# A DeltaNet language-model tower on one core: two sets of V transposes move into the levels, K transposes and projections change places

## The chip, the cores and the metric

One core of a Trainium2 chip runs the whole program. The metric is the device time in microseconds (us), from the start of the program to its end; the median of three executions is compared. Times inside one execution come from the hardware profiler.

## The reference

The model is one layer of a small language model over 16 sequences of 256 tokens with 256 features: an embedding, an attention of the gated DeltaNet kind, and a mixture of 8 experts. Nearly all of the time goes into the attention:

```python
q = _short_conv(x @ Wq, conv_q).reshape(b, t, h, d)
k = _short_conv(x @ Wk, conv_k).reshape(b, t, nh, h, d).transpose(0, 1, 3, 2, 4)
v = _short_conv(x @ Wv, conv_v).reshape(b, t, nh, h, dv).transpose(0, 1, 3, 2, 4)
beta = 2.0 * jax.nn.sigmoid(x @ Wb).reshape(b, t, nh, h).transpose(0, 1, 3, 2)
g = -jnp.exp(A_log) * jax.nn.softplus(x @ Wa + dt_bias)
q = _l2norm(q) * d ** (-0.5)
k = _l2norm(k)
def step(S, inp):
    qt, kt, vt, bt, gt = inp
    S = S * jnp.exp(gt)[..., None, None]
    for i in range(nh):
        ki, vi, bi = (kt[:, :, i], vt[:, :, i], bt[:, :, i])
        kS = jnp.einsum('bhd,bhde->bhe', ki, S)
        S = S + bi[..., None, None] * (ki[..., None] * (vi - kS)[:, :, None, :])
    o = jnp.einsum('bhd,bhde->bhe', qt, S)
    return (S, o)
```

There are 8 heads of size 128 and 3 key/value pairs per token (`nh`). The short convolution takes 4 tokens and ends in a silu. The output is normed, gated with silu(x @ Wg) and projected by Wo.

## The kernel before

The recurrence is computed in chunks of 32 tokens, which with 3 pairs per token are 96 rows. One *body* handles one chunk of one head for all 16 sequences; 8 heads by 8 chunks make 64 bodies. They run in a hardware loop of 32 turns with two bodies each; `u` is 0 in the first body of a turn and 1 in the second. Each engine has its own program with that loop, and semaphores order them. There is no scheduler: the order of the lines of each engine's program is the order of its instructions.

Body `it` solves the triangular system of its chunk, and prepares chunk `it + 2` by the way. On TensorE it runs:

- the *head*: `grams` (16 products of the keys of chunk it + 1, four to each of four PSUM banks, which VectorE's `system` turns into the matrix `up`), then the items of the list `PRE`;
- three *levels* that invert the triangular matrices from blocks of 12 to 96. In each level there is a *first product* (L618, 16 small matmuls into the banks `wa_` and `wb_`), which VectorE masks into `p2` (L957, "the mask"), then a *second product* (L632, from the masked result), which VectorE subtracts (L969). Levels 0 and 1 end in a *turn*: 16 transposes (L642) that ScalarE copies out (L773). After the first product stand the items of `SLOTS[lev][0]`, and after the second those of `SLOTS[lev][1]`;
- the *tail*: products with the state (L649), with the inverse (L660), the outputs (L669), the update of the state (L675, which VectorE adds up in L991), and a product for the norm (L679).

An *item* is a piece of independent work that passes through one of two PSUM banks `pj`, which alternate from item to item. There are 18 in a body:

- `c 0` to `c 6`: a projection (L560) of chunk it + 2, of V, V, V, K, K, K and Q. ScalarE copies it (L710) and multiplies it by a tap (L711); VectorE's `conv` does the three other taps (L813);
- `vn 0` to `vn 3`: four transposes each (L564) of V of this chunk, which ScalarE scales into `xs` (L723, four instructions);
- `kn 0` to `kn 3`: the same for K into `kd` (L719);
- `d` and `s`: products of the decay (L552, L554), of which ScalarE takes exponentials (L696, L699, L704);
- `g`: the gate projection (L560 with `w_g`), with a silu on ScalarE (L714).

Before TensorE starts item k, ScalarE must have finished item k - 2, which had the same bank:

```python
if not (isinstance(k, int) and k < 2):
    pe.wait_ge(S["item_out"], k - 1)
```

ScalarE takes the items in the same order. In the head it also does `root`, a square root for the system of the next chunk. Its functions lie in tables; a change of the table is an instruction of its own (ACT_TABLE_LOAD). Who needs an item: the mask and the products of the levels need none of them. VectorE's `conv(0)` needs c 0 and stands ahead of the mask of level 0, `conv(1)` and `conv(2)` stand in level 0, `conv(3)` and `conv(4)` in level 1, the last two behind the levels. VectorE asks for vn 3, and thus for all V sets, behind the levels, and the state's update there needs all K sets.

The lists and the indices that are worked out from them (`place`, `STREAM.index`) are the same for TensorE, ScalarE, VectorE, GpSimd and SyncE (SP).

Of the kernel before, what the change touches and what calls it, by code (L numbers as in the profile page):

```python
# [35 lines left out]
TRASH = E * CAP  # L36

ORDER = [4, 5, 6, 0, 1, 2, 3]
PRE = [("c", 0), ("vn", 0), ("c", 1), ("vn", 1), ("c", 2), ("vn", 2), ("c", 3), ("vn", 3)]
SLOTS = [([("c", 4), ("kn", 0)], [("c", 5), ("kn", 1)]),  # L40
         ([("c", 6), ("kn", 2)], [("kn", 3)]),
         ([("d", 0), ("s", 0)], [("g", 0)])]
STREAM = PRE + [s for a, b in SLOTS for s in a + b]
FIRST = [("c", k) for k in range(TT)] + [("d", 0), ("s", 0)]
NF, NS = len(FIRST), len(STREAM)
# [345 lines left out]
def attention(nc, t, head, ident, o_dram, sem):  # L391

    with ExitStack() as ctx:
# [56 lines left out]
        def lo_hi(ap3, lev, half):  # L450

            w = BASE << lev
            return ap3.rearrange("p b (m two w) -> p b m two w", two=2, w=w)[:, :, :, half, :]

        def pairs(eng, body):

            with eng.Fori(0, IT // 2) as i:
                for u in range(2):
                    body(i * 2 + u, u)
# [83 lines left out]
        def _(pe):  # L543
# [43 lines left out]
            def body(it, u):  # L587
# [3 lines left out]
                def stream(items):  # L591
                    for kind, a in items:
                        if kind == "c" and a == 0:

                            pe.wait_ge(S["w"], ((it + 2) // NC_ + 1) * 16)
                        if kind == "g":
                            pe.wait_ge(S["wg"], (it // NC_ + 1) * 16)
                        item(kind, a, base + k[0], it + 2, it, u)
                        k[0] += 1
# [3 lines left out]
                for g in grams(it + 1, 1 - u):  # L603
                    if g == 2:
                        pe.wait_ge(S["rt"], it + 1)
                    elif g < 2:
                        pe.wait_ge(S["state"], it * 4 + 3 + g)
                stream(PRE)
                pe.wait_ge(S["zl"], 16 * NQ * (it + 1))
                pe.wait_ge(S["up"], 4 * (it + 2))  # L610
                for lev in range(LEVELS):
                    last = lev == LEVELS - 1
                    for g in range(2):
# [6 lines left out]
                        mm.then_inc(S["p2"], 1)  # L620
                    stream(SLOTS[lev][0])
                    for g in range(2):
# [11 lines left out]
                        mm.then_inc(S["zn"], 1)  # L634
                    stream(SLOTS[lev][1])
                    if not last:
# [46 lines left out]
        @block.scalar  # L683
        def _(act):
            k_parity = [0]

            def item(kind, a, k, n, it, u):

                bank = pj[:, k_parity[0] % 2, :]
                k_parity[0] += 1  # L690
                act.wait_ge(S["item"], k + 1)
                if kind == "d":
                    if not (isinstance(n, int) and n == 0):
                        act.wait_ge(S["up"], 4 * n)
                        act.wait_ge(S["upq"], n)
                    act.activation(edx[0:R, :, 0:R].rearrange("p b (c i) -> p b c i", i=NH),  # L696
                                   bank[0:R, :].rearrange("p (b c) -> p b c", b=B).unsqueeze(3).to_broadcast(
                                       [R, B, C, NH]), ACT.Exp)
                    ins = act.activation(edx[:, :, R:], bank.rearrange("p (b c) -> p b c", b=B), ACT.Exp,  # L699
                                         bias=t["start"][:, bass.ds(n, 1)])  # L700
                elif kind == "s":
                    if not (isinstance(n, int) and n < 2):
                        act.wait_ge(S["sdec"], n - 1)
                    ins = act.activation(sdn[:, u if it is not None else n, :], bank[:, 0:B], ACT.Exp)  # L704
                elif kind == "c":
                    if a == 0:
                        act.wait_ge(S["halo"], n + 1)
                        act.wait_ge(S["wc"], 16 if it is None else ((it + 2) // NC_ + 1) * 16)
                    tile = ORDER[a]
                    act.copy(raw[:, tile, :, CS - 1:], bank)  # L710
                    ins = act.mul(cv[:, tile, :, :], bank, cw[:, tile, CS - 1:CS])  # L711
                elif kind == "g":
                    act.wait_ge(S["og"], it + 1)
                    ins = act.activation(gate[:, :], bank, ACT.Silu)  # L714
                elif kind == "kn":

                    for j in range(4):
                        b = 4 * a + j
                        ins = act.mul(kd[:, b, :], bank[0:R, j * HD:(j + 1) * HD], sm[:, u, 3, b:b + 1])  # L719
                else:  # L720
                    for j in range(4):
                        b = 4 * a + j
                        ins = act.mul(xs[0:R, b, :], bank[0:R, j * HD:(j + 1) * HD], sm[:, u, 4, b:b + 1])  # L723
                ins.then_inc(S["item_out"], 1)

            def silu(pos, n, v):
                tile = ORDER[pos]
                act.wait_ge(S["conv"], n * NCV + (CS - 1) * (pos + 1))
                if tile < QT:
                    dst = kq[:, v, :, tile:R:NH]  # L730
                elif tile == QT:
                    dst = kq[:, v, :, R:]
                else:
                    dst = vq[:, v, :, tile - QT - 1::NH]
                act.activation(dst, cv[:, tile, :, :], ACT.Silu).then_inc(S["silu"], 1)

            def root(n, v):
                act.wait_ge(S["small"], NSM * n + 4)
                act.activation(sm[:, v, 4, :], sm[:, v, 0, :], ACT.Sqrt).then_inc(S["sn"], 1)

            for n in range(2):
                for k, (kind, a) in enumerate(FIRST):
                    item(kind, a, n * NF + k, n, None, None)
                for pos in range(TT):
                    silu(pos, n, n)
                if n == 0:
                    root(0, 0)

            def body(it, u):
                base = it * NS + N0  # L750
                k = [0]

                def stream(items):
                    for kind, a in items:
                        item(kind, a, base + k[0], it + 2, it, u)
                        k[0] += 1

                act.wait_ge(S["small"], NSM * (it + 1))
                act.wait_ge(S["sn"], it + 1)
                stream(PRE[0:4])  # L760
                root(it + 1, 1 - u)
                stream(PRE[4:])
                for lev in range(LEVELS):
                    stream(SLOTS[lev][0])
                    stream(SLOTS[lev][1])
                    if lev < LEVELS - 1:
                        w = BASE << lev
                        for g in range(2):

                            act.wait_ge(S["ytt"], NY * it + 2 * lev + g + 1)  # L770
                            src = GT[g][0:R, :, :].rearrange("p k (j r) -> p (k j) r", r=P)[:, :, 0:R].rearrange(
                                "p j (m two w) -> p j m two w", two=2, w=w)
                            act.copy(lo_hi(yt, lev, 1)[:, 8 * g:8 * g + 8], src[:, :, :, 1, :]).then_inc(S["y"], 1)  # L773
                for g in range(4):
                    act.wait_ge(S["ks"], 4 * it + g + 1)
                    act.copy(xs[R:, 4 * g:4 * g + 4, :], KSB[g][R:, :]).then_inc(S["qs"], 1)
                silu(0, it + 2, u)
                silu(1, it + 2, u)
                for g in range(4):
                    act.wait_ge(S["x"], 4 * it + g + 1)  # L780
                    act.copy(xs[0:R, 4 * g:4 * g + 4, :], XB[g][0:R, :]).then_inc(S["xo"], 1)
                silu(2, it + 2, u)
                silu(3, it + 2, u)
                act.wait_ge(S["o"], it + 1)
                act.activation(osq[:, :], o_ps, ACT.Square).then_inc(S["osq"], 1)
                silu(4, it + 2, u)
                silu(5, it + 2, u)
                act.wait_ge(S["qsq"], 2 * it + 1)
                silu(6, it + 2, u)
                act.wait_ge(S["rms"], it + 1)  # L790
                act.activation(rt[:, :], rms_ps, ACT.Sqrt, bias=t["eps_rms"][:, :]).then_inc(S["rt"], 1)  # L791

            pairs(act, body)

        @block.vector
# [766 lines left out]
```

## Time and profile before

| | us |
|---|---|
| median of three runs (5131.98 to 5154.44) | 5143.55 |
| the profiled execution | 5157.11 |
| its span | 5155.4 |
| TensorE busy (share of the span) | 4654.1 (90%) |
| VectorE busy | 3419.7 (66%) |
| ScalarE busy | 2537.3 (49%) |
| GpSimd busy | 835.7 (16%) |

The mean granted clock of TensorE was 0.892 of its full speed. The embedding ends and the first body begins about 190 us after the start, and the bodies last until some 4540 us; the experts follow.

How to read what follows: in a timeline each row gives the start, the time over all instructions that the row merges, the engine, the line, the operation, output and inputs, and how many there were. A number in square brackets is the idle time of the engine ahead of the row, and what ended it.
### The profile page before, as it was taken

The page shows a single profiled execution, that of the slowest core. Times are in us where ns is not written, and L with a number is a line of the kernel's source. Part 1 is how long each engine was busy: PE and PEld are TensorE (multiplying, and loading weights), DVE is VectorE, ACT ScalarE, POOL GpSimd, SP SyncE. Part 2 cuts the span into 40 slices and gives each one's busy share as a digit, 9 for nine tenths or more (in the row PEclk, how much of TensorE's full clock was granted, in tenths as well). Part 3 has the DMA queues.
Part 4 walks back from the last instruction along what each step waited for, and adds up shares of the span by engine and source line. Part 5 has one row for each costly group of instructions (what it writes and reads, how often), then busy time and mean ns, then how long its engine had stood idle before and what let it go on. Part 6 is the DMA issues. An engine that isn't in the chain of part 4 may idle for free. (4 is left out here: it accounts for less than half of the span.)

```text
span 5155.4 us, 90127 instructions
## 1 busy us (share of the span) xinstructions
PE 4654.1 (90%) x31444; PEld 3765.5 (73%) x31444; DVE 3419.7 (66%) x7646; ACT 2537.3 (49%) x5151; POOL 835.7 (16%) x649
## 2 busy tenths in 40 slices
PE   2799999999999999999999999999999999987994
PEld 1577777777777777777777777777777777775773
DVE  5776777777777777777777777777677777743011
ACT  2555555555555555555555555555555555532220
POOL 3111111111111111111111111111111111112002
PEclk8888988989998899888888999888899888988997
DMA  3000100000001000010000000100010000144222
GB/s 126 8 12 12 19 14 13 12 17 14 13 13 19 13 13 11 12 19 11 13 12 19 14 13 13 18 14 11 11 20 14 12 12 11 20 128 135 89 83 78
DMA packets 543206, 142.42 MB, mean 28 GB/s; under 512 B 466672, under 2 KB 527600, under 8 KB 542160
## 3 DMA queue, kind: packets, MB, share of 16 engines
q1 hardware_dynamic: 531792, 116.47, 11.2%
q0 software_dynamic: 4608, 12.59, 0.7%
q8 instruction: 328, 5.37, 0.4%
q10 hardware_dynamic: 6272, 6.29, 0.3%
q14 instruction: 206, 1.69, 0.1%
HBM read 78.56 MB, written 56.32 MB: 26 GB/s over the span
## 5 line engine op out<-in xcount | busy, mean ns | idle before, releaser
L813 DVE SCALAR_TENSOR_TENSOR cv<-raw,cw,cv 128x512 f32<-128x512 f32 x1386 | 1132.8, 822 | 34.0 <-ACT cv L711 1.4
L560 PE MATMUL pj<-xnT,w_h 128*128 (+1 forms) x1848 | 923.9, 624 | 223.6 <-ACT cv L711 218.6
L710 ACT COPY raw<-pj 128x512 f32<-128x512 f32 x462 | 273.2, 591 | 914.1 <-PE pj L560 827.6
L560 PEld LDWEIGHTS pj<-xnT,w_h 128*128 128x128 f32 x1848 | 321.0, 193 | 507.7 <-ACT cv L711 273.4
L1009 POOL TENSOR_TENSOR edx<-edx,qmask 96x512 f32<-96x512 f32 x66 | 83.1, 1259 | 1602.0 <-ACT sdn L704 1602.0
L719 ACT ACTIVATE kd<-pj,sm 96x128 f32<-96x128 f32 x1024 | 287.7, 365 | 87.7 <-PE pj L564 87.7
L981 DVE SCALAR_TENSOR_TENSOR xs<-tb,sm,xs 96x128 f32<-96x128 f32 x512 | 137.9, 339 | 280.1 <-PE tb L649 280.1
L711 ACT ACTIVATE cv<-pj,cw 128x512 f32<-128x512 f32 x462 | 317.2, 687 | 0.0
L1016 POOL TENSOR_TENSOR og<-rt,gate 128x512 f32<-128x512 f32 x65 | 105.1, 1617 | 1274.1 <-DVE rt L822 1274.1
L618 PE MATMUL wb_<-zy,up 96*96 96x48 f32 x3072 | 292.4, 248 | 0.0
L723 ACT ACTIVATE xs<-pj,sm 96x128 f32<-96x128 f32 x1024 | 287.0, 366 | 0.0
L618 PE MATMUL wa_<-zy,up 96*96 96x48 f32 x3072 | 284.7, 246 | 0.0
L618 PEld LDWEIGHTS wa_<-zy,up 96*96 96x96 f32 x3072 | 277.8, 165 | 0.0
L618 PEld LDWEIGHTS wb_<-zy,up 96*96 96x96 f32 x3072 | 276.5, 165 | 0.0
L669 PE MATMUL ta<-up,xs 128*128 128x32 f32 x2048 | 244.0, 279 | 0.0
L669 PEld LDWEIGHTS ta<-up,xs 128*128 128x128 f32 x2048 | 243.0, 198 | 0.0
L560 PE MATMUL pj<-xnT,w_g 128*128 x256 | 236.6, 1079 | 5.6 <-ACT sdn L704 5.3
L564 PEld LDWEIGHTS pj<-ident,vq 128*96 128x96 f32 x1024 | 125.9, 131 | 150.3 <-issue 149.9
L820 DVE RECIPROCAL rt<-rt 128x512 f32<-128x512 f32 x65 | 217.2, 3342 | 0.5 <-ACT rt L791 0.5
L969 DVE TENSOR_TENSOR zy<-zy,wb_ 96x384 f32<-96x384 f32 x192 | 105.6, 550 | 167.4 <-PE wb_ L632 167.4
L957 DVE TENSOR_TENSOR p<-wa_,lmask 96x384 f32<-96x384 f32 x192 | 105.8, 551 | 161.4 <-PE wa_ L618 161.3
L649 PEld LDWEIGHTS tb<-state,kq 128*128 128x128 f32 x1024 | 165.0, 242 | 63.3 <-issue 63.3
(262 smaller groups left out, 9702.6 us busy)
## 6 DMA issues: line engine op xcount, KB each, us to landing
o_dram<-og SPq DMA_DIRECT2D x64, 256.0 KB, 3.5
o_in<-o_dram SPq DMA_DIRECT2D x64, 256.0 KB, 4.8
zd_dram<-zl SPq DMA_DIRECT2D x65, 144.0 KB, 2.2
zy<-zd_dram SPq DMA_DIRECT2D x520, 18.0 KB
ud_dram<-up SPq DMA_DIRECT2D x520, 9.0 KB
w1s<-in_L_ffn_w SPq DMA_DIRECT2D x8, 1024.0 KB, 6.4
w2s<-in_L_ffn_w SPq DMA_DIRECT2D x8, 1024.0 KB, 9.9
w_h<-in_w_heads SPq DMA_DIRECT2D x9, 896.0 KB, 5.0
```

Of the source, the lines that this page charges most:

```text
L560: mm = pe.matmul(bank, w, src, start=(h2 == 0), stop=(h2 == KD_ - 1))
L564: mm = pe.transpose(bank[0:R, j * HD:(j + 1) * HD], src[:, 4 * a + j, :], ident[:, :])
L618: mm = pe.matmul(GW[g][0:R, j * R // 2:(j + 1) * R // 2], up[0:R, u, b, 0:R], lo_hi(zt, lev, 0)[:, b], start=True, stop=True)
L649: mm = pe.matmul(KSB[g][:, j * HD:(j + 1) * HD], kq[:, u, b, :], state[:, b, :], start=True, stop=True)
L669: mm = pe.matmul(o_ps[:, b * C:(b + 1) * C], xs[:, b, :], up[:, u, b, R:], start=True, stop=True)
L710: act.copy(raw[:, tile, :, CS - 1:], bank)
L711: ins = act.mul(cv[:, tile, :, :], bank, cw[:, tile, CS - 1:CS])
L719: ins = act.mul(kd[:, b, :], bank[0:R, j * HD:(j + 1) * HD], sm[:, u, 3, b:b + 1])
L723: ins = act.mul(xs[0:R, b, :], bank[0:R, j * HD:(j + 1) * HD], sm[:, u, 4, b:b + 1])
L813: dve.scalar_tensor_tensor(out=cv[:, tile, :, :], in0=raw[:, tile, :, i:i + C], scalar=cw[:, tile, i:i + 1], in1=cv[:, tile, :, :], op0=AL ...
L820: dve.reciprocal(rt[:, :], rt[:, :]).then_inc(S["rr"], 1)
L981: ins = dve.scalar_tensor_tensor(out=xs[0:R, b, :], in0=KSB[g][0:R, j * HD:(j + 1) * HD], scalar=sm[:, u, 5, b:b + 1], in1=xs[0:R, b, :], ...
```

## The change

Two sets of V transposes leave the head: `PRE` has six items in place of eight, and starts with two projections. vn 2 and vn 3 stand in level 0, and what stood there moves on: c 5 and kn 1 to the first slot of level 1, kn 2 and c 6 together into its second slot, kn 3 ahead of `d` in level 2, and `s` behind the second product of level 2. `root` stands after three items in place of four.

```diff
-PRE = [("c", 0), ("vn", 0), ("c", 1), ("vn", 1), ("c", 2), ("vn", 2), ("c", 3), ("vn", 3)]
+PRE = [("c", 0), ("c", 1), ("vn", 0), ("c", 2), ("vn", 1), ("c", 3)]
-SLOTS = [([("c", 4), ("kn", 0)], [("c", 5), ("kn", 1)]),
+SLOTS = [([("c", 4), ("vn", 2)], [("vn", 3), ("kn", 0)]),
...
                 act.wait_ge(S["sn"], it + 1)
-                stream(PRE[0:4])
+                stream(PRE[0:3])
                 root(it + 1, 1 - u)
-                stream(PRE[4:])
+                stream(PRE[3:])
```

In TensorE's program of a body the rows from the head to the second product of level 0 were these (L560 a projection, L564 a transpose set, L618 and L632 the first and second product; L549 reads a semaphore's value for an item):

```order
L564 MATMUL pj<-ident,vq 96x128 x4
L549 REGISTER_ALU
L560 MATMUL pj<-xnT,w_h 128x512 x2
L549 REGISTER_ALU
L564 MATMUL pj<-ident,vq 96x128 x4
L609 REGISTER_ALU
L610 REGISTER_ALU
L618 MATMUL wa_<-zy,up 96x48 x8
L618 MATMUL wb_<-zy,up 96x48 x8
```

and now they are

```order
L564 MATMUL pj<-ident,vq 96x128 x4
L549 REGISTER_ALU
L560 MATMUL pj<-xnT,w_h 128x512 x2
L609 REGISTER_ALU
L610 REGISTER_ALU
L618 MATMUL wa_<-zy,up 96x48 x8
L618 MATMUL wb_<-zy,up 96x48 x8
L549 REGISTER_ALU
L560 MATMUL pj<-xnT,w_h 128x512 x2
L549 REGISTER_ALU
L564 MATMUL pj<-ident,vq 96x128 x4
```

The head ends with a projection, and a V set follows c 4 behind the first product.

On TensorE ahead of the turn of level 1 (L642), as a difference:

```order
 L549 REGISTER_ALU
 L564 MATMUL pj<-ident,kq 96x128 x4
+L549 REGISTER_ALU
+L560 MATMUL pj<-xnT,w_h 128x512 x2
 L642 MATMUL tb<-ident,zy 96x96 x8
 L642 MATMUL ta<-ident,zy 96x96 x8
```

c 6 now stands right ahead of the turn. On TensorE behind the first product of level 2 (L552 is d, L554 is s):

```order
+L564 MATMUL pj<-ident,kq 96x128 x4
+L549 REGISTER_ALU
 L551 REGISTER_ALU
 L552 MATMUL pj<-gtri,suf 128x512
+L623 REGISTER_ALU
+L632 MATMUL wa_<-zy,p 96x48 x8
+L623 REGISTER_ALU
+L632 MATMUL wb_<-zy,p 96x48 x8
 L549 REGISTER_ALU
 L554 MATMUL pj<-gtri,ones 128x16
```

kn 3 now stands ahead of d, and s has changed places with the second product.

On ScalarE the head of a body loses a V set between its first two projections (L710 and L711 a projection, L723 a V set):

```order
 L711 ACTIVATE cv<-pj,cw 128x512
 L691 REGISTER_ALU
-L723 ACTIVATE xs<-pj,sm 96x128 x4
-L691 REGISTER_ALU
 L710 COPY raw<-pj 128x16x32
 L711 ACTIVATE cv<-pj,cw 128x512
```

The two projections stand next to each other.

## Rows read from the trace of the kernel before

**Rows 1.** Waits: engine, tile and line, for whom: total us, times, longest.
```profile
PE pj L560 <- ACT cv L711: 218.6, 193, 2.3
```

**Rows 2.** Timeline of TensorE in body A, head, level 0 and level 2.
```profile
2575.12 1.98 PE L560 MATMUL pj<-xnT,w_h 128*128 x4 [1.04 <-ACT cv L711]
...
2578.36 1.98 PE L560 MATMUL pj<-xnT,w_h 128*128 x4 [0.83 <-ACT cv L711]
...
2583.87 1.48 PE L618 MATMUL wa_<-zy,up 96*96 96x48 f32 x16
...
2586.55 1.95 PE L560 MATMUL pj<-xnT,w_h 128*128 x4
2588.34 0.60 PE L564 MATMUL pj<-ident,kq 128*96 128x128 f32 x4
2588.77 1.48 PE L632 MATMUL wa_<-p,zy 96*96 96x48 f32 x16
...
2604.34 1.48 PE L618 MATMUL wa_<-zy,up 96*96 96x48 f32 x16
...
2607.11 1.17 PE L552 MATMUL pj<-gtri,suf 32*128 32x512 f32 x2
...
2608.45 2.80 PE L632 MATMUL wa_<-zy,p 96*96 96x48 f32 x16
...
2613.61 3.75 PE L560 MATMUL pj<-xnT,w_g 128*128 x4
```

**Rows 3.** Timeline of ScalarE in body A: first projection, V set, d's exponential.
```profile
2573.89 0.59 ACT L710 COPY raw<-pj 128x512 f32<-128x512 f32 x1 [4.73 <-DVE sm L842]
...
2574.95 1.12 ACT L723 ACTIVATE xs<-pj,sm 96x128 f32<-96x128 f32 x4
...
2611.08 0.67 ACT L699 ACTIVATE edx<-pj,start 128x512 f32<-128x512 f32 x1
```

**Rows 4.** Timeline of VectorE in body A: last state, convolution 0, mask of level 0.
```profile
2567.61 1.12 DVE L991 SCALAR_TENSOR_TENSOR state<-state,sdec,tb 128x128 f32<-128x128 f32 x4 [0.28 <-PE tb L675]
...
2582.97 3.86 DVE L813 SCALAR_TENSOR_TENSOR cv<-raw,cw,cv 128x512 f32<-128x512 f32 x3
2586.76 0.54 DVE L957 TENSOR_TENSOR p<-wa_,lmask 96x384 f32<-96x384 f32 x1
```

**Rows 5.** Timeline of ScalarE in the head of body B.
```profile
2505.38 1.28 ACT L710 ACT_TABLE_LOAD   x1 [6.67 <-PE pj L560]
```

**Rows 6.** Timeline of TensorE in body B, head, level 0 and level 2.
```profile
2507.90 2.66 PE L560 MATMUL pj<-xnT,w_h 128*128 x4 [2.31 <-ACT cv L711]
...
2522.58 1.48 PE L632 MATMUL wa_<-p,zy 96*96 96x48 f32 x16
...
2538.14 1.48 PE L618 MATMUL wa_<-zy,up 96*96 96x48 f32 x16
...
2546.30 3.75 PE L560 MATMUL pj<-xnT,w_g 128*128 x4
```

**Rows 7.** Stretch in B's head: engines' busy us, then PEclk, DMA share, GB/s.
```profile
2509.00:2511.00 2.00, 2.00 (x7) 0.87 (x5) 2.00 (x9) 0.41 (x1) 0.00 (x0) 0.52 0.03 8
```

**Rows 8.** Timeline of VectorE in body B: mask of level 0.
```profile
2519.20 0.55 DVE L957 TENSOR_TENSOR p<-wa_,lmask 96x384 f32<-96x384 f32 x1 [0.23 <-PE wa_ L618]
```

**Rows 9.** Two stretches of body A: PE, PEld, DVE, ACT, POOL busy; PEclk, DMA.
```profile
2584.00:2607.00 23.00, 23.00 (x221) 19.94 (x219) 16.24 (x23) 10.99 (x32) 3.98 (x3) 1.00 0.12 19
2607.00:2617.00 10.00, 10.00 (x43) 7.50 (x42) 5.06 (x18) 4.66 (x5) 2.57 (x2) 0.55 0.06 17
```

**Rows 10.** Line L632, levels 0 and 1, then level 2: ns minimum, median, maximum.
```profile
L632 PE MATMUL wa_<-p,zy x2048: 207/248/249, 212.0 to 4506.0; 96*96 96x48 f32 x187
...
L632 PE MATMUL wa_<-zy,p x1024: 247/360/397, 231.6 to 4516.0; 96*96 96x48 f32 x171
```

**Rows 11.** Line L560, projections of a body, then gate projection: ns as above.
```profile
L560 PE MATMUL pj<-xnT,w_h x1848: 592/592/1222, 130.5 to 4503.9; 128*128 x179, 128*128 128x512 f32 x6
...
L560 PE MATMUL pj<-xnT,w_g x256: 593/1061/1218, 236.0 to 4521.4; 128*128 x128
```

More of the change, by code:

```diff
@@ L38 @@
 ORDER = [4, 5, 6, 0, 1, 2, 3]
-PRE = [("c", 0), ("vn", 0), ("c", 1), ("vn", 1), ("c", 2), ("vn", 2), ("c", 3), ("vn", 3)]
-SLOTS = [([("c", 4), ("kn", 0)], [("c", 5), ("kn", 1)]),
-         ([("c", 6), ("kn", 2)], [("kn", 3)]),
-         ([("d", 0), ("s", 0)], [("g", 0)])]
+PRE = [("c", 0), ("c", 1), ("vn", 0), ("c", 2), ("vn", 1), ("c", 3)]
+SLOTS = [([("c", 4), ("vn", 2)], [("vn", 3), ("kn", 0)]),
+         ([("c", 5), ("kn", 1)], [("kn", 2), ("c", 6)]),
+         ([("kn", 3), ("d", 0)], [("s", 0), ("g", 0)])]
 STREAM = PRE + [s for a, b in SLOTS for s in a + b]
```

## The prediction, made before the change was run

> **What bounds the kernel now.** I read four views in this order: the list of waits, the timelines of TensorE, VectorE and ScalarE over one pair of bodies, the single lines of L632 and L560, and the stretches with their granted clock. 64 bodies make up nearly all of the span, so 1 us in each body is 64 us; half a per cent, about what a measurement of this kernel can tell from no change, is 26 us, or 0.4 us per body.
>
> TensorE is the engine to watch, and it stands still in one place: in the head, where a projection waits until ScalarE has emptied its bank [rows 1]; that is 218.6 us, or 3.4 us per body. The body that I call A (2568 to 2637 us) has three such waits, 1.04 us and twice 0.83 us [rows 2]. A transpose set costs TensorE 0.43 us (2588.34 to 2588.77) and ScalarE 1.12 us; a projection 1.79 us (2586.55 to 2588.34) and 1.06 us (2573.89 to 2574.95) [rows 2, 3]. Alternating them gives ScalarE 2.2 us of work for 2.2 us of TensorE's, and two banks cannot hide the hand-over on both sides.
>
> Behind TensorE stands VectorE. In A it works without a gap from the state of the body before up to the mask: the mask of level 0 does not wait for its product, it starts when convolution 0 ends, at 2586.76 [rows 4], and is written at 2587.30. TensorE takes it up at 2588.77, 1.47 us later [rows 2]. So the head can shrink by that much in A and no more.
>
> Body B (2498 to 2568 us) opens a turn of the loop. ScalarE loads a table after the first projection has arrived (2505.38 to 2506.66) [rows 5], TensorE waits 2.31 us for it [rows 6], and the granted clock falls to 0.52 between 2509 and 2511 us [rows 7]. The mask there had waited 0.23 us for its product (2519.20), so VectorE could have written it at 2519.5; the second product starts at 2522.58 [rows 6, 8]. B can give up to 3.0 us.
>
> The second bound is TensorE's clock. It is full from level 0 into level 2 (1.00 from 2584 to 2607 us) and falls as the small d and s and the last second product come (0.55 from 2607 to 2617 us) [rows 9]. The lines say that this is the rule: the second product of levels 0 and 1 has a median of 248 ns, its fellow of level 2 360 ns [rows 10], and the gate projection 1061 ns where a body's projections have 592 ns [rows 11]. These are the 2.4 and 1.2 GHz levels.
>
> **The change part by part.** Nothing is added or removed: the same 18 items go over the same two banks, no wait and no DMA is new, and the banks alternate as before.
>
> *Head of A.* ScalarE still needs 1.06 us per projection, 1.12 us per transpose set, and some 0.12 us for each hand-over. The new walk: c0 as before, which ScalarE takes up at 2573.89 [rows 3], c1 behind it on TensorE at 2573.5, vn0 at 2575.2 (c0 has left its bank), c2 at 2576.9 (c1 has left at 2576.75), vn1 at 2578.65, c3 at 2580.1 (c2 has left at 2580.0), the first product at 2581.9 instead of 2583.87. With its 2.68 us, c4 and vn2 TensorE is ready for the second product at 2586.75, and waits for the mask until 2587.4. So the waits of the head are now 1.2, 1.0 and 0.65 us, as long together as before; the body is 1.4 us earlier because two transpose sets (0.86 us) are gone, and with them gaps of 0.1 to 0.2 us where one item follows another.
>
> *Head of B.* The same walk, with the table load ahead of c0 on ScalarE and the root's own load, which stays between the third item and c2's turn: waits of about 1.15 us before vn0, 0.65 us before c2, 1.5 us before c3. TensorE is ready at 2519.3, the mask at 2519.5: a gain of 3.0 us if the clock holds. If it falls as it did in this body, c2 takes 3.5 us and the gain is about 2.1 us. I take 2.2, since waits of nearly the old sum remain. The mean of A and B is 1.8 us.
>
> *Transposes in the levels.* vn2 takes the place of kn0 before the mask arrives; what is added behind the second product is two sets, 2 x 0.43 = 0.9 us, on TensorE's path, which had no gap there. ScalarE has room: in the levels it waits for TensorE. vn3 and kn0 next to each other, and kn2 ahead of c6, need ScalarE for 2.2 us in all while TensorE works 2.6 us or more before it wants the bank again: no new wait. The copies of the turned block in level 1 now stand behind c6 on ScalarE, done some 3.4 us before level 2's second product asks for them. VectorE's convolutions 3 to 6 find their projections done. SP's loads of the next head's weights wait for c6, which now comes one slot later, but SP reaches that wait only after the small inverses, later still: nothing.
>
> *Level 2.* Before, TensorE ran first product, d, s, second product: 9.27 us from the first product to the gate projection in A, 8.16 in B [rows 2, 6]. The floor of this stretch is not TensorE. The gate projection needs d's bank, and ScalarE frees it at 2611.75, 4.64 us after d began (2607.11) [rows 2, 3]: a table load and two exponentials. Now kn3 goes ahead of d, so d begins 2.77 + 0.43 = 3.2 us after the first product, and the gate 7.9 us after it. The s of 16 columns, in front of which the clock fell, follows the second product instead of standing ahead of it, and c6 stands close ahead of level 2's turn. So I expect the second product at full clock and the fall after it. Mean before 8.7, after 7.9, of which 0.43 is kn3's own, already counted: -1.2 us. Ends: 0 (the clock falls where it fell) and -1.2 (the floor binds). I take the floor, since the slow second product is what stands above it: 5.16 us in A (2608.45 to 2613.61) against 2.7 us at full clock.
>
> *Gate projection.* 3.5 us at half clock, 1.8 at full (1061 against 592 ns [rows 11]). Ends -1.7 and 0; I take -0.2, since a later fall still meets it.
>
> *Level 0.* New is a wait of 0.65 us with a small second product behind it and then small work up to c5: vn3, kn0, turn, first product, 7.5 us without a projection. Before, c5 stood in that gap, and it was level 2 that had a long run of small work. If the clock falls here, the 1.7 us of vn3, kn0 and turn take twice as long. Ends 0 and +1.7 per body; I take a fall in one body of three, +0.6.
>
> Here a rule speaks against the change. In B a wait of 2.31 us was followed by a fall [rows 6, 7]; in A waits of 0.83 and 1.04 us were not. The Trainium skill, "TensorE: Matmul & The Clock Gate", section "A second HAM failure mode: psum-queue depth-cycling", describes a kernel in which frequent short idle times between groups of matmuls let the clock go up and down and cost throughput. A's waits in the head do not bear that out. By it the fall of level 0 would come in most bodies, which is the second rival.
>
> **Sum per body:** -1.8 + 0.9 - 1.2 - 0.2 + 0.6 = -1.7 us, over 64 bodies -109 us. The profiled execution took 5157.1 us (span 5155.4), so it would take 5048. The median of the three runs is 13.6 us lower, 5143.6, so I forecast **5035 us**.
>
> **The rivals.** (1) *The clock costs what it cost.* Then only head and transposes count: -1.8 + 0.9 = -0.9 us per body, -58 us, 5086 us. For it: the run of small work at level 2 is only broken up, not shorter than some 8 us. (2) *Slower: the clock falls at level 0.* The wait for the mask and the small second product behind it bring it down in nearly every body, it stays down until c5 (vn3, kn0, turn and half of the first product, 0.9 + 1.3 + 1.3 = 3.5 us of work, take twice as long), and level 2 gains nothing: -0.9 + 3.5 = +2.6 us, +166 us, 5310 us. It decides from a loss of 0.9 us per body on; one short fall in each body (+1.7) gives 5195. Against it: no second product of level 0 or 1 was ever slow, 249 ns at most [rows 10]. (3) *The gain does not arrive.* ScalarE's larger share in the levels or the waits of the new head (ScalarE's 2.2 us beside TensorE's in threes instead of pairs) take back the 0.9 us: 5130 to 5160 us. For it: the sum of the head's waits is not smaller. (4) *The clock stays up through the gate projection.* Then -1.7 instead of -0.2, and no fall in level 0: -1.8 + 0.9 - 1.2 - 1.7 = -3.8 us, -243 us, 4900 us at best; with falls at level 0 in half of the bodies about 4955.
>
> **How the numbers follow.** Forecast 0.50 (own range 4985 to 5085), rival 1 0.20, rival 2 0.10, rival 3 0.12, rival 4 0.08. The range leaves out the lower half of rival 4, the upper half of rival 3 and rival 2, together under 2 in 10: 4970 to 5130 us. Faster by over 0.5% (under 5118): forecast, rivals 1 and 4 without their edges, 0.76. Slower by over 0.5%: rival 2 and the edge of 3, 0.11. Within: 0.13.
>
> **What would show it.** In the head of A the second product of level 0 should wait for VectorE's mask, some 0.6 us, and follow it at once; between the last state and that product 18.7 us instead of 20.0. L632's row of level 2 should drop from 360 towards 248 ns, and the gate should wait for ScalarE's L699. If the rows of levels 0 and 1 rise above 248 ns, rival 2 is at work. If ScalarE appears as the releaser of transposes in the levels, rival 3. The prediction is wrong in its largest term if level 2 keeps its 360 ns.

## The result and the profile after

| | before | after |
|---|---|---|
| median of 20 runs, us | 5146.41 (5126.07 to 5167.90) | 5126.76 (5113.01 to 5145.12) |
| profiled execution, span, us | 5155.4 | 5117.2 |
| mean granted clock | 0.892 | 0.893 |

The ratio is 0.9963, with a 95% interval from 0.9950 to 0.9977: 0.4% faster, some 20 us, which is within half a per cent. The forecast was a gain of 109 us; the time lies 3 us below the upper end of the range.

The new walk of the head came out as written. TensorE's timeline of a body A after the change (start, us, line; in brackets the idle time ahead and what ended it):

```profile
2412.07 3.60 PE L560 MATMUL pj<-xnT,w_h 128*128 x8
2415.51 0.60 PE L564 MATMUL pj<-ident,vq 128*96 128x128 f32 x4
2416.94 1.98 PE L560 MATMUL pj<-xnT,w_h 128*128 x4 [0.83 <-ACT cv L711]
...
2420.19 1.98 PE L560 MATMUL pj<-xnT,w_h 128*128 x4 [0.83 <-ACT cv L711]
2422.01 1.48 PE L618 MATMUL wa_<-zy,up 96*96 96x48 f32 x16
...
2427.81 1.56 PE L632 MATMUL wa_<-p,zy 96*96 96x48 f32 x16 [0.73 <-DVE p L957]
...
2430.56 0.90 PE L564 MATMUL pj<-ident,vq 128*96 128x128 f32 x4
...
2445.48 1.48 PE L618 MATMUL wa_<-zy,up 96*96 96x48 f32 x16
...
2448.70 1.12 PE L552 MATMUL pj<-gtri,suf 32*128 32x512 f32 x2
2449.75 1.56 PE L632 MATMUL wa_<-zy,p 96*96 96x48 f32 x16
2451.14 2.69 PE L632 MATMUL wb_<-zy,p 96*96 96x48 f32 x16
2453.77 0.60 PE L554 MATMUL pj<-gtri,ones 32*128 32x16 f32 x2
2454.30 3.78 PE L560 MATMUL pj<-xnT,w_g 128*128 x4
```

VectorE's timeline of the same body has the mask that TensorE waits for, and the last state from which the head is counted:

```profile
2408.07 1.12 DVE L991 SCALAR_TENSOR_TENSOR state<-state,sdec,tb 128x128 f32<-128x128 f32 x4
...
2423.43 3.86 DVE L813 SCALAR_TENSOR_TENSOR cv<-raw,cw,cv 128x512 f32<-128x512 f32 x3
2427.21 0.54 DVE L957 TENSOR_TENSOR p<-wa_,lmask 96x384 f32<-96x384 f32 x1
```

From 2409.19 (the state's end) to the second product at 2427.81 are 18.62 us, against 20.04 before [rows 2, 4]. The mask is taken up at once; TensorE waits 0.73 us for it. The list of waits (total us, times, longest) tells the same for all bodies: the wait for ScalarE [rows 1] has halved, and one for the mask, which was not there, has come (12.1 of the 62.4 us belong to level 2). The last line is a wait of the gate projection for ScalarE:

```profile
PE pj L560 <- ACT cv L711: 106.1, 129, 2.1
...
PEld wa_ L632 <- DVE p L957: 62.4, 73, 1.3
...
PE wa_ L632 <- DVE p L957: 35.7, 54, 1.1
...
PE pj L560 <- ACT sdn L704: 4.4, 9, 0.5
```

The stretches of this body (PE, PEld, DVE, ACT, POOL busy us, PEclk, DMA share, GB/s) show the clock, which before was full from level 0 into level 2 [rows 9]:

```profile
2422.00:2429.80 7.80, 7.07 (x65) 5.79 (x63) 7.62 (x10) 3.37 (x8) 4.75 (x3) 1.00 0.28 39
2429.80:2434.40 4.60, 4.60 (x35) 4.53 (x35) 3.74 (x6) 2.61 (x9) 0.00 (x0) 0.63 0.14 23
2434.40:2449.70 15.30, 15.30 (x137) 12.37 (x134) 8.33 (x18) 6.61 (x19) 0.00 (x0) 1.00 0.01 2
2449.70:2457.90 8.20, 8.20 (x40) 5.96 (x40) 3.84 (x12) 5.01 (x6) 2.58 (x2) 0.59 0.06 19
```

It falls in level 0, behind the wait and the second product, and again in the second product of level 2. The lines L632 (levels 0 and 1, then level 2, in two halves) and L560 of the whole run (ns minimum, median, maximum), beside [rows 10, 11]:

```profile
L632 PE MATMUL wb_<-p,zy x2048: 248/248/362, 210.4 to 4467.2; 96*96 96x48 f32 x187
...
L632 PE MATMUL wa_<-zy,p x1024: 248/248/362, 229.3 to 4477.2; 96*96 96x48 f32 x171
...
L632 PE MATMUL wb_<-zy,p x1024: 248/360/362, 230.7 to 4479.7; 96*96 96x48 f32 x171
```

```profile
L560 PE MATMUL pj<-xnT,w_g x256: 641/1061/1222, 233.0 to 4483.3; 128*128 x128
```

By these medians only the first half of level 2's second product runs at the full clock. The gate still has 1061 ns.

**Where the time went.** From the starts of these rows in each of 60 bodies (all but the first four) the body, in the mean, splits into stretches: *head*, from the last state to the second product of level 0; *levels 0 and 1*, from there to the first product of level 2; *level 2*, from there to the gate projection; *gate*, from there to L649; and the tail. "Low" is the time per body at 1.2 GHz, and a "fall" in a stretch is any such time in it.

| us per body | head | levels 0, 1 | level 2 | gate | tail | body | low | bodies with a fall in levels 0, 1 |
|---|---|---|---|---|---|---|---|---|
| before | 21.87 | 15.57 | 8.55 | 3.51 | 18.48 | 67.98 | 14.2 | 0 |
| after | 19.78 | 16.51 | 9.22 | 3.49 | 18.48 | 67.48 | 14.3 | 15 |
| difference | -2.09 | +0.94 | +0.67 | -0.02 | 0.00 | -0.50 | | |

Two transpose sets make 0.88 of the plus, 0.44 in each of the two stretches. The rest in levels 0 and 1, 0.50, goes with the clock: low time there rose from none to 1.02 us. In the head it fell from 0.97 us to none. In level 2 it hardly changed (3.76 and 3.85), and its rest of 0.23 us is not explained by that.

The means hide two kinds of body. In the kernel before, 23 of the 60 bodies reached the gate 7.55 or 7.56 us after the first product of level 2, with the first half of the second product at the full clock; the other 37 had a slow row in that half too, and took 8.07 to 9.82 us. The median of 360 ns did not show the 23. After the change 7 of the 60 bodies take 7.99 or 8.00 us, and the others 8.63 to 10.03 us.

### The profile page after: what moved, and what is told of

It is laid out like the page before. It is cut to its first block and busy times, and to the rows that moved or that the text cites. A ratio compares the mean times of both kernels' runs of the same rounds, so it can differ in the third digit from the quotient of the medians.

```text
span 5117.2 us, 90127 instructions
## 1 busy us (share of the span) xinstructions
PE 4666.3 (91%) x31444; PEld 3769.1 (74%) x31444; DVE 3406.2 (67%) x7646; ACT 2560.5 (50%) x5151; POOL 835.3 (16%) x649
## 5 line engine op out<-in xcount | busy, mean ns | idle before, releaser
L560 PE MATMUL pj<-xnT,w_h 128*128 (+1 forms) x1848 | 881.9, 606 | 111.2 <-ACT cv L711 106.1
L710 ACT COPY raw<-pj 128x512 f32<-128x512 f32 x462 | 273.6, 592 | 752.4 <-PE pj L560 656.5
L560 PEld LDWEIGHTS pj<-xnT,w_h 128*128 128x128 f32 x1848 | 321.6, 191 | 404.1 <-issue 261.0
L723 ACT ACTIVATE xs<-pj,sm 96x128 f32<-96x128 f32 x1024 | 288.5, 366 | 146.2 <-PE pj L564 146.2
L711 ACT ACTIVATE cv<-pj,cw 128x512 f32<-128x512 f32 x462 | 318.1, 689 | 0.0
L618 PEld LDWEIGHTS wa_<-zy,up 96*96 96x96 f32 x3072 | 282.5, 165 | 32.3 <-issue 32.3
L618 PE MATMUL wb_<-zy,up 96*96 96x48 f32 x3072 | 293.7, 249 | 0.0
L618 PE MATMUL wa_<-zy,up 96*96 96x48 f32 x3072 | 285.9, 246 | 0.0
L618 PEld LDWEIGHTS wb_<-zy,up 96*96 96x96 f32 x3072 | 277.7, 166 | 0.0
L560 PE MATMUL pj<-xnT,w_g 128*128 x256 | 235.1, 1074 | 4.5 <-ACT sdn L704 4.4
L957 DVE TENSOR_TENSOR p<-wa_,lmask 96x384 f32<-96x384 f32 x192 | 105.6, 550 | 196.0 <-PE wa_ L618 196.0
L632 PE MATMUL wa_<-p,zy 96*96 96x48 f32 x2048 | 194.2, 248 | 35.9 <-DVE p L957 35.7
L564 PEld LDWEIGHTS pj<-ident,vq 128*96 128x96 f32 x1024 | 117.9, 132 | 148.0 <-ACT cv L711 78.3
L632 PEld LDWEIGHTS wa_<-p,zy 96*96 96x96 f32 x2048 | 185.6, 165 | 50.6 <-DVE p L957 50.3
```

The costliest lines, as they stand in the source:

```text
L560: mm = pe.matmul(bank, w, src, start=(h2 == 0), stop=(h2 == KD_ - 1))
L564: mm = pe.transpose(bank[0:R, j * HD:(j + 1) * HD], src[:, 4 * a + j, :], ident[:, :])
L618: mm = pe.matmul(GW[g][0:R, j * R // 2:(j + 1) * R // 2], up[0:R, u, b, 0:R], lo_hi(zt, lev, 0)[:, b], start=True, stop=True)
L632: mm = pe.matmul(GW[g][0:R, j * R // 2:(j + 1) * R // 2], lhs, rhs, start=True, stop=True)
```

## The experiments

All ratios are to the kernel before, on the same chip, with 95% intervals. The first table of the order, `PRE`, is that of the change unless it says "kernel before". The three lines of a diff are the slots of levels 0, 1 and 2.

**Taking the change apart (e1, e2).** e1 is the kernel before with level 2 alone in the new order:

```diff
-         ([("c", 6), ("kn", 2)], [("kn", 3)]),
-         ([("d", 0), ("s", 0)], [("g", 0)])]
+         ([("c", 6), ("kn", 2)], []),
+         ([("kn", 3), ("d", 0)], [("s", 0), ("g", 0)])]
```

> The kernel before with level 2 alone in the new order: kn3 ahead of d, s behind the second product. Theory 1 (level 2 gives nothing: the clock falls there as before, and kn3 and s lengthen the stretch from the first product of level 2 to the gate projection): that stretch, 8.55 us in the mean before, becomes about 8.9 to 9.4 us with 0.44 of it taken from level 1; the time changes by 0 to +0.4 us per body, ratio 1.000 to 1.006. Theory 2 (the level-2 order is good, as predicted, and another part of the change ate it): the stretch falls to about 8 us, ratio 0.990. PE's rows of L632 in level 2 tell: median 360 ns by theory 1, towards 248 by theory 2.

Measured: 0.9929 (0.9904 to 0.9954). Theory 2 holds for it, with about half of what was forecast: level 2 takes 8.34 us with kn3's 0.44 in it, 0.65 us less without it where the prediction had 1.2. It has 1.96 us of low clock in place of 3.76. In L632 both halves of level 2 have come down, as the prediction had it:

```profile
L632 PE MATMUL wa_<-zy,p x1024: 248/248/362, 232.6 to 4465.1; 96*96 96x48 f32 x171
...
L632 PE MATMUL wb_<-zy,p x1024: 248/248/362, 234.5 to 4466.9; 96*96 96x48 f32 x171
```

e2 is the other half: the changed kernel with level 2 in the old order.

```diff
-         ([("c", 5), ("kn", 1)], [("kn", 2), ("c", 6)]),
-         ([("kn", 3), ("d", 0)], [("s", 0), ("g", 0)])]
+         ([("c", 5), ("kn", 1)], [("kn", 2), ("c", 6), ("kn", 3)]),
+         ([("d", 0), ("s", 0)], [("g", 0)])]
```

> The changed kernel with level 2 in the old order: kn3 behind c6 in level 1, then d and s together, the gate after the second product. Theory 1: the part of the change in level 2 costs 0.4 us per body beyond kn3's own 0.44, so this one is 0.4 us per body faster than the changed kernel: ratio to the kernel before 0.991. Theory 2: it loses what level 2 gave, ratio 1.000 or more.

Measured: 0.9977 (0.9957 to 0.9998), between the two theories. The bodies say why they miss: 67.98 us with neither half, 67.19 with level 2 alone (e1), 67.53 with the rest alone (e2), 67.48 with both. If the halves added up, both would give 66.74. So each half of the change is good for something by itself, and together they give 0.50 us, hardly more than the rest alone (0.45) and less than level 2 alone (0.79).

**Level 0 (e3, e5, e6).** In e3 a projection stands behind level 0's second product again:

```diff
-SLOTS = [([("c", 4), ("vn", 2)], [("vn", 3), ("kn", 0)]),
-         ([("c", 5), ("kn", 1)], [("kn", 2), ("c", 6)]),
+SLOTS = [([("c", 4), ("vn", 2)], [("vn", 3), ("c", 5)]),
+         ([("kn", 0), ("kn", 1)], [("kn", 2), ("c", 6)]),
```

> The changed kernel with c5 and kn0 exchanged, so that level 0 has a projection behind its second product again. Theory 1 (the clock falls in level 0 in about half of the bodies that don't open a loop turn, since there the wait for the mask is followed by small work only; 0.33 us per body in the mean): no low clock between the second product of level 0 and level 2, and from the one to the other 16.0 us in all bodies instead of 16.66 and 16.01; ratio 0.992. Rival: the falls come from the wait for the mask itself and stay where they are: ratio 0.996 as the changed kernel.

Measured: 0.9981 (0.9963 to 1.0000), and 17 bodies with a fall there in place of 15. The rival holds: a projection behind the second product does not keep the falls away.

e5 puts transposes into the wait for the mask:

```diff
-SLOTS = [([("c", 4), ("vn", 2)], [("vn", 3), ("kn", 0)]),
+SLOTS = [([("vn", 2), ("c", 4), ("vn", 3)], [("kn", 0)]),
```

> The changed kernel with level 0's first slot vn2, c4, vn3 and its second kn0: the transposes vn3 stand in the 0.65 us in which TensorE waits for the mask, instead of behind the second product. Theory 1 (that wait, followed by the small second product, is what lets the clock fall in level 0): the wait shrinks to about 0.2 us, the low clock between the second product of level 0 and level 2 (15 of 61 bodies, 0.96 us per body) goes, the stretch from the one to the other is 15.6 us instead of 16.33; ratio to the kernel before 0.985 to 0.990. Rival (the falls depend on the rhythm of the bodies and not on this wait): they stay, only vn3's 0.43 us is hidden in A; ratio 0.993.

Measured: 0.9890 (0.9862 to 0.9918). The ratio is that of theory 1, the reason is not: 13 bodies still have a fall there. Levels 0 and 1 are 0.46 us shorter where there is no fall (B, 16.01 to 15.55), which is vn3's own work, now hidden; in A, where the falls are, they are 0.28 us shorter in the mean (17.01 to 16.73), and another 0.28 us comes from level 2 (9.22 to 8.94). The wait is shorter, not gone: ahead of L632 in levels 0 and 1, PE and its loads wait 34.4 us in all for L957, 86.0 in the changed kernel.

e6 takes the wait away at its source. VectorE does convolution 0 behind the mask:

```diff
                 scale_outputs(it)
-                conv(0, it + 2)
...
-                        conv(2 * lev + 1, it + 2)
+                        conv(0 if lev == 0 else 3, it + 2)
...
-                    if not last:
-                        conv(2 * lev + 2, it + 2)
+                    if lev == 0:
+                        conv(1, it + 2)
+                        conv(2, it + 2)
+                    elif not last:
+                        conv(4, it + 2)
```

> The changed kernel with VectorE's convolution 0 behind the mask of level 0, the first convolution of level 0 behind its subtraction. Theory (VectorE's row of work up to the mask bounds the head): TensorE's wait for L957 goes, from the last state to the second product of level 0 some 18.0 us instead of 18.62 in A, and about as before in B, where the wait was 0.1; the falls of the clock in level 0 go with the wait; ratio 0.985 to 0.991. Rival: VectorE, now later in level 0, makes TensorE wait at the turn (L969 as releaser), ratio 0.996 or more.

Measured: 0.9792 (0.9765 to 0.9819), more than expected. The head is 17.75 us in A and 20.36 in B (18.62 and 20.95). No body has a fall in level 0 or 1, and these take 15.94 us in all of them. L632 for levels 0 and 1 has no slow row. Of the idle time ahead of all of L632, 15.2 us still end with the mask (L956 in this kernel); in the trace all of it lies ahead of the loads of level 2, and none in level 0:

```profile
L632 PE MATMUL wa_<-p,zy x2048: 207/248/248, 207.4 to 4375.4; 96*96 96x48 f32 x187
...
L632 PE MATMUL wb_<-p,zy x2048: 248/248/248, 208.7 to 4376.7; 96*96 96x48 f32 x187
...
its engine sat idle before it (us, times) until:
  issue: 33.4, 44
  DVE p L956: 15.2, 20
```

Control for e6, the same edit in the kernel before (e10):

> The kernel before with convolution 0 behind the mask of level 0 and nothing else. Theory (before, TensorE's head and not VectorE's row bounded the start of the second product; it took the mask up 2.0 us after it was written): the distance from the last state to the second product of level 0 stays at 21.9 us, ratio 0.997 to 1.003. Rival (VectorE's row bounded the body before, too): about 0.6 us per body, ratio 0.992.

Measured: 1.0004 (0.9983 to 1.0026); the head stays at 21.91 us. So VectorE's row was no bound before the change, and became one by it.

**Is the length of the body a cause? (e7, e14, e15).** Each adds a second product for the norm, 0.87 us of work per body:

```diff
+                pe.matmul(rms_ps, t["one_d"][:, :], osq[:, :], start=True, stop=True)
                 pe.matmul(rms_ps, t["one_d"][:, :], osq[:, :], start=True, stop=True).then_inc(S["rms"], 1)
```

In the changed kernel:

> The changed kernel with the product for the norm at the end of each body issued twice (the same numbers), 0.87 us more work on TensorE per body and nothing else. If work alone counts: +0.87 us per body, +56 us, ratio to the kernel before 1.007. If the rhythm in which the clock falls decides (where in the body it falls and for how long depends on the distance from body to body): another low time per body than 14.1 us, and the time moves by something else, down or up; ratio 0.985 to 1.02 but not 1.007.

Measured: 1.0014 (0.9988 to 1.0039), 0.5% above the changed kernel and not 1.1%. Low time per body stays (14.3 us); its place moves: 21 bodies with a fall in level 0, level 2 down from 9.22 to 8.92 us.

In e1:

> e1 (level 2 alone in the new order, 0.993) with the product for the norm issued twice, 0.87 us more of work per body. Work alone: ratio 0.993 + 0.011 = 1.004, and low clock from the first product of level 2 to the gate stays near 2.0 us per body. If the length of the body sets where the falls settle: that low time moves by 1 us or more, and the ratio lies off 1.004 by over 0.004.

Measured: 1.0055 (1.0035 to 1.0075), near work alone; low time in level 2 is 2.37 us in the mean, with 3.10 in A (1.54 in e1) and 1.64 in B (2.38). By the bounds set ahead, work alone.

In the kernel before:

> The kernel before with the product for the norm issued twice, 0.87 us more of work per body. Work alone: 56 us, ratio 1.011, low time per body 14.2 us as before. If the length of the body sets where the falls settle: ratio off 1.011 by over 0.004, as in the changed kernel, where the same work cost 0.005.

Measured: 1.0062 (1.0041 to 1.0083), 0.6% for work of 1.1%; low time per body stays (14.1 us), but level 2 is 0.31 us shorter. By the bound set ahead, 0.004 off 1.011, this is not work alone. The three together: the place and price of a fall do shift when only the length of the body changes, by up to 1.6 us of low time in one stretch, but not always, and not in one direction.

**Level 2 once more (e12, e13).** e12 is e6 with level 2 as in e2:

> The kernel with convolution 0 behind the mask (0.979), level 2 in its old order (kn3 in level 1, d, s, then the second product). Theory (the level-2 order of the change is worth 0.6 to 0.8 us per body, as in the kernel before, where TensorE does not wait for the mask): 0.987 to 0.991, low clock between the first product of level 2 and the gate above 3.8 us. Rival (with a short head the order of level 2 gives nothing, with or without that wait): 0.978 to 0.983.

Measured: 0.9775 (0.9751 to 0.9800) beside e6's 0.9792. The rival holds: with the short head level 2's order gives nothing, with or without the wait for the mask. e13 has the short head of e6 and c6 where e1 has it:

```diff
-SLOTS = [([("c", 4), ("vn", 2)], [("vn", 3), ("kn", 0)]),
-         ([("c", 5), ("kn", 1)], [("kn", 2), ("c", 6)]),
+SLOTS = [([("c", 4), ("vn", 2)], [("vn", 3), ("c", 5), ("kn", 0)]),
+         ([("kn", 1), ("c", 6), ("kn", 2)], []),
```

> The kernel with the short head and convolution 0 behind the mask (0.979), with levels 1 and 2 as in e1: c5 behind vn3 in level 0, kn1, c6 and kn2 in level 1's first slot, nothing in its second, then kn3, d, second product, s. If c6's place decides what level 2's order is worth: low clock from the first product of level 2 to the gate falls from 3.8 to about 2 us per body as in e1, ratio 0.969 to 0.974. If the body's length decides: 3 us or more of low clock there, ratio 0.976 to 0.985.

Measured: 0.9764 (0.9740 to 0.9787), 3.18 us of low clock in level 2. c6's place is a small part at most.

**A projection inside level 2 (e4, e8, e11, e9).** In e4 c6 and kn3 change places:

```diff
-         ([("c", 5), ("kn", 1)], [("kn", 2), ("c", 6)]),
-         ([("kn", 3), ("d", 0)], [("s", 0), ("g", 0)])]
+         ([("c", 5), ("kn", 1)], [("kn", 2), ("kn", 3)]),
+         ([("d", 0), ("c", 6)], [("s", 0), ("g", 0)])]
```

> The changed kernel with c6 and kn3 exchanged: the projection c6 stands behind d, ahead of the second product of level 2. Theory (a projection ahead of it keeps the clock up): L632's rows of level 2 at 248 ns, low clock from the first product of level 2 to the gate falls from 3.9 us per body to under 2, the stretch is about 8.5 to 9 us though it has 1.35 us more work in it; ratio 0.98 to 0.99. Rival (the clock falls in the now longer run of small work in level 1, or falls in level 2 all the same): low clock appears between c5 and level 2, ratio 0.995 to 1.005.

Measured: 0.9677 (0.9648 to 0.9707), low time per body 9.8 us. It is the largest single effect, and not quite where it was expected: low time in level 2 stays (3.60 us), the gate (2.55 us) and the tail (17.52) gain. With vn3 ahead of the mask too (e8, the slots of e5's level 0):

> The kernel with c6 behind d in level 2 (ratio 0.968), with vn3 ahead of the mask as well (level 0's first slot vn2, c4, vn3). If both count as work: vn3's 0.43 us hidden in A and the falls in level 0 fewer, 0.3 to 0.8 us per body, ratio 0.958 to 0.964. If the rhythm decides: low time per body moves from 9.5 us in either direction, ratio 0.95 to 0.99.

Measured: 0.9624 (0.9583 to 0.9665), as work would have it, low time 9.2 us. In the kernel before (e11), whose head has no wait for the mask:

```diff
-         ([("c", 6), ("kn", 2)], [("kn", 3)]),
-         ([("d", 0), ("s", 0)], [("g", 0)])]
+         ([("kn", 2)], [("kn", 3)]),
+         ([("d", 0), ("c", 6)], [("s", 0), ("g", 0)])]
```

> The kernel before, its head unchanged, with c6 behind d in level 2, kn3 in level 1 and s behind the second product. If c6's place pays by itself (the clock of level 2 and of what follows), 1.5 to 2 us per body: ratio 0.972 to 0.981. If it pays only with the short head: ratio 0.99 to 1.0.

Measured: 0.9631 (0.9601 to 0.9661): better than expected, and no worse than the change with it (e4, 0.9677). In this edit `s` moves behind the second product too; what c6 alone does there was not run in the kernel before. Low time per body is 6.9 us, and the gate in L560 is fast:

```profile
L560 PE MATMUL pj<-xnT,w_g x256: 592/593/1222, 240.9 to 4325.6; 128*128 x128
```

e9 joins the short head, e6's edit and e4's slots:

> Both changes that paid on top of the changed kernel: c6 behind d in level 2 (0.968 alone) and convolution 0 behind the mask (0.979 alone, 1.15 us per body less than the changed kernel). If both add up: 0.968 - 0.017 = 0.951. If the place at which the clock falls moves with the body's length: 0.955 to 0.985. No low clock between the second product of level 0 and level 2 if TensorE's wait for the mask caused it.

Measured: 0.9350 (0.9312 to 0.9388), 4795 us, the fastest version here; it beats the sum of its parts. Low time is 3.7 us per body. The page's row of the clock over 40 slices, and TensorE in the level 2 of one body:

```profile
PEclk9899999999999999899999999999999999898997
```

```profile
2212.11 1.52 PE L618 MATMUL wb_<-zy,up 96*96 96x48 f32 x16
2213.57 1.12 PE L552 MATMUL pj<-gtri,suf 32*128 32x512 f32 x2
2214.62 1.98 PE L560 MATMUL pj<-xnT,w_h 128*128 x4
2216.44 1.48 PE L632 MATMUL wa_<-zy,p 96*96 96x48 f32 x16
2217.76 1.52 PE L632 MATMUL wb_<-zy,p 96*96 96x48 f32 x16
2219.21 0.39 PE L554 MATMUL pj<-gtri,ones 32*128 32x16 f32 x2
2219.53 1.98 PE L560 MATMUL pj<-xnT,w_g 128*128 x4
2221.35 1.95 PE L649 MATMUL tb<-state,kq 128*128 128x128 f32 x16
```

The second product takes 2.77 us (2216.44 to 2219.21), the gate 1.82 us (to 2221.35).

The stretches of these kernels (us per body):

| | head | levels 0, 1 | level 2 | gate | tail | body | low | falls in levels 0, 1 |
|---|---|---|---|---|---|---|---|---|
| e1 | 21.75 | 15.31 | 8.34 | 3.55 | 18.23 | 67.19 | 11.5 | 0 |
| e2 | 19.78 | 17.30 | 8.43 | 3.43 | 18.58 | 67.53 | 15.0 | 21 |
| e3 | 19.79 | 16.46 | 9.31 | 3.51 | 18.48 | 67.54 | 14.6 | 17 |
| e5 | 19.80 | 16.14 | 8.94 | 3.50 | 18.40 | 66.78 | 13.6 | 13 |
| e6 | 19.06 | 15.94 | 9.19 | 3.53 | 18.32 | 66.04 | 12.9 | 0 |
| e4 | 19.84 | 15.21 | 10.45 | 2.55 | 17.52 | 65.57 | 9.8 | 12 |
| e11 | 21.95 | 13.79 | 9.39 | 2.26 | 17.40 | 64.80 | 6.9 | 0 |
| e9 | 19.26 | 14.66 | 8.99 | 2.11 | 17.03 | 62.04 | 3.7 | 0 |

## Why the prediction was wrong

**Head, A: right.** A gain of 1.4 us was forecast, 1.35 came (19.97 to 18.62), by the steps as written: the mask became the bound, with a wait of 0.73 us in the body shown where 0.65 was worked out (0.66 in the mean of the A bodies). The three waits of that body come to 2.39 us, against 2.70 before, where the working had them as long together. e6 confirms the bound and e10 that it is new.

**Head, B: right in kind, too small.** 2.2 us were taken, between 2.1 and 3.0; 2.82 came (23.77 to 20.95). The choice leant on a fall of the clock in B's head that would stay; the low time there went from 1.94 us in these bodies to none.

**Transposes: right.** 0.44 us in levels 0 and 1 (B, which has no falls there: 15.57 to 16.01), and kn3 in level 2.

**Level 0: right.** +0.6 was taken, +0.50 came (0.94 less 0.44), with a fall in one body of four where one of three was taken; a single body with a long fall (22.57 us in levels 0 and 1, against 16.02 without a fall) makes 0.11 of it, so the size is in part luck. The place and the new wait for the mask are borne out: the kernels with that wait (the changed one, e2 to e5, e7 and e8) have 9 to 21 bodies with a fall in levels 0 and 1, those without it (before, e1, e6 and e9 to e15) have none. e6 takes the wait away with TensorE's program unchanged, and the falls go. But the wait does not decide alone in which body the clock falls: in the changed kernel all 15 are A bodies, while B bodies wait up to 1.1 us for the mask (0.4 in the mean) and none of them has one, and in e5, with an A wait of 0.29 us in place of 0.66, there are still 13. What else decides it stays open. The rule of the Trainium skill that was held against the change ("TensorE: Matmul & The Clock Gate", section "A second HAM failure mode: psum-queue depth-cycling") agrees with these traces in part for this wait, with 15 of the 60 bodies and not most. It does not for the waits of 0.83 us between projections in the head of A, behind which the clock stayed at 1.00.

**Level 2: wrong, and it is the step that failed.** The prediction put it at -1.2 us per body, with the ScalarE floor as the new bound: the second product at full clock, the fall behind it, the gate 7.9 us after the first product. Measured: 9.22 us in place of 8.55, +0.23 beyond kn3's own work. The floor itself was worked out well: L699 ended 7.81 us after the first product, and the gate never started before 7.99. But only 7 of 60 bodies came down to it, and TensorE's waits for ScalarE ahead of the gate make 4.4 us in the whole run. In the others the clock still fell, by the medians in the middle of the second product: its first half got fast, its second stayed at 360 ns, s behind it ran slow (0.60 us in the body shown), and the gate as before. The step is wrong by 1.4 us per body, or 92 us, and with the other terms it takes the forecast to what the traces show (-2.09 + 0.88 + 0.50 + 0.23 - 0.02 = -0.50 us per body, 32 us; the two profiled executions are 38 us apart, the medians 20).

The step let every body come down to the floor. In the kernel before, 23 of 60 bodies already took no more than 7.56 us, so those had nothing to gain, and with kn3 ahead of d the shortest body takes 0.44 us more.

The idea itself was not empty: e1 shows it at work in the kernel before: level 2 is 0.65 us shorter once kn3's own work is taken off, and 22 of 60 bodies come within 0.03 us of 7.99. The prediction worked out the clock of level 2 as if it stood alone. The changed kernel against e2, and e6 against e12, show that with the short head the order of level 2 is worth nothing in the whole. It is not the wait for the mask that spoils it (e12) and hardly c6's place (e13). That the length of the body shifts where the falls settle is seen in e7, e14 and e15, but not so regularly that it explains e1 against the changed kernel; this stays open.

**Gate: -0.2 taken, -0.02 came.**

**The rivals.** What came lies between the first (the clock costs what it cost, 5086 us) and the third (the gain does not arrive, 5130 to 5160 us). The first was right about level 2's 3.8 us of low time. The third's reason, ScalarE holding up the levels, did not occur: no wait for it ahead of an item of the levels shows in the rows above, and its waits in the head halved. The chance of 0.50 on a gain in the clock was too high for a term that rested on a slow median and no row with the new order.

## What to carry to other kernels

Where TensorE's clock goes up and down within a loop body, a price for a fall that was read at one place does not move along with the instructions: try such an order on the chip before counting on it, and give the unchanged low time as the likeliest case. Once a wait has been taken off one engine, look at which engine's row ends last at that point: here moving one convolution behind the mask was worth nothing before the change (1.0004) and 1.7% after it. And a large matmul among small ones can do more than the work it hides: one projection set ahead of the last small products, by a swap with a transpose set, took the changed kernel from 0.9963 to 0.9677 (e4).

## What the runs showed that was not expected

One projection moved by a slot or two, with `s` behind the second product, took low time from 14.2 to 6.9 us per body (e11), and with the short head and e6's edit to 3.7 us (e9), with the same instructions on TensorE in number and kind. In e9 a body takes 62.0 us against 68.0. Comparing e11 with the kernel before, 7.3 us less low time went with a body 3.2 us shorter; if all of that is the clock, a microsecond at 1.2 GHz costs a little under half of one, as an estimate.

More work did not cost its length: 0.87 us of matmuls per body, 56 us in all, cost the kernel before 0.6% (32 us) and the changed one 0.5%, and e1 1.3% (65 us).
